# A depthwise convolution on four quarters of TensorE's array: the order of long and short products within a pair

**Profile.** How to read it: one execution, slowest core, us unless ns; L and a number is a source line. 1 busy time by engine, 2 the same in 40 slices (tenths; PEclk the granted TensorE clock), 3 DMA queues, 4 the chain that set the end, 5 groups by cost and what they waited for, 6 DMA issues and landing times.

```text
span 956.2 us, 32520 instructions
## 1 busy us (share of the span) xinstructions
PE 919.5 (96%) x13824; PEld 738.9 (77%) x13824; DVE 889.2 (93%) x1734; ACT 662.5 (69%) x1306; POOL 869.6 (91%) x716
## 2 busy tenths in 40 slices
PE   0799999999999999999999999999999999999996
PEld 0487788788888788778878888888888868878885
DVE  5799999999999999999999999999999999999953
ACT  1667767766866866876766776776786676686670
POOL 0599999999999999999999999999999999999997
PEclk9999999999999999999999999999999999999998
DMA  8869999999999999999999999999999999999745
GB/s 351 366 241 369 399 402 398 397 399 391 405 406 395 398 399 391 407 403 399 398 394 391 403 399 403 401 395 401 392 403 405 395 390 397 392 401 405 290 196 210
DMA packets 42193, 362.74 MB, mean 379 GB/s; under 512 B 5056, under 2 KB 9280, under 8 KB 9280
## 3 DMA queue, kind: packets, MB, share of 16 engines
q1 hardware_dynamic: 42048, 360.67, 94.7%
HBM read 184.49 MB, written 176.16 MB: 377 GB/s over the span
## 4 chain that ended last, share of the span: by engine, by line
PE 89%; DVE 3%; DMA 3%; POOL 2%; issue 1%; SPq 0%; POOLq 0%; ACT 0%; DVEq 0%
PE conv L362 87%; DMA x<-x_in 3%; PE averages L329 3%; DVE moments L230 2%; POOL x L473 2%; DVE t L268 1%; POOLq L58 0%; ACT L194 0%; DVE moments L249 0%; SPq L131 0%; DVE square_sum L254 0%; POOL newton_a L453 0%; DVE scratch L241 0%; SPq L151 0%; POOL rstd L455 0%
## 5 line engine op out<-in xcount | busy, mean ns | idle before, releaser
L362 PE MATMUL conv<-g,weights 64*64 64x448 f32 (+1 forms) x12288 | 915.3, 449 | 0.0
L362 PEld LDWEIGHTS conv<-g,weights 64*64 64x64 f32 x12288 | 701.6, 133 | 173.8 <-issue 82.5
L473 POOL TENSOR_TENSOR x<-x,t 128x896 f32<-128x896 f32 x384 | 796.7, 2106 | 34.3 <-DVE t L268 34.2
L201 ACT ACTIVATE g<-x,shift,rstd 128x336 f32<-128x336 f32 x1016 | 577.0, 662 | 242.9 <-DVE t L268 239.1
L268 DVE SCALAR_TENSOR_TENSOR t<-conv,bias_plus_one,g 128x896 f32<-128x896 f32 x384 | 433.0, 1128 | 42.5 <-PE conv L362 41.7
L230 DVE BATCH_NORM_STATS2 moments<-x 128x6 f32<-128x336 f32 x1024 | 447.5, 495 | 1.3 <-DMA x<-x_in 1.3
L329 PEld LDWEIGHTS averages<-moments,matrices 64*64 64x64 f32 x1024 | 57.8, 136 | 31.0 <-issue 19.6
L329 PE MATMUL averages<-moments,matrices 64*64 64x16 f32 x1024 | 50.1, 204 | 25.7 <-DVE moments L230 25.6
L183 ACT ACTIVATE weights<-taps,tap_scale 128x504 f32<-128x504 f32 x96 | 61.6, 712 | 0.0
L329 PEld LDWEIGHTS averages<-square_sum,matrices 64*64 64x64 f32 x512 | 42.3, 134 | 3.4 <-DVE square_sum L254 3.0
L329 PE MATMUL averages<-square_sum,matrices 64*64 64x16 f32 x512 | 35.8, 193 | 2.3 <-DVE square_sum L254 2.2
(11 more groups left out here) (15 smaller groups left out, 36.9 us busy)
## 6 DMA issues: line engine op xcount, KB each, us to landing
x<-x_in SPq DMA_DIRECT2D x128, 1344.0 KB, 12.1
out<-x SPq DMA_DIRECT2D x128, 1344.0 KB, 8.9
taps<-taps_in SPq DMA_DIRECT2D x32, 252.0 KB, 11.9
matrices<-matrices_in SPq DMA_DIRECT2D x1, 64.0 KB, 8.1
masks<-masks_in SPq DMA_DIRECT2D x1, 1.5 KB, 8.2
alpha<-alpha_in SPq DMA_DIRECT2D x1, 0.5 KB, 8.4
bias<-bias_in SPq DMA_DIRECT2D x1, 0.5 KB, 9.2
```

The source lines that it names most:

```text
L201: last = nc.scalar.activation(g[:, u % G_SLOTS, :, b, 1:1 + PATCHES], x[:, u % X_SLOTS, :, b, :], ACT.Identity, scale=rstd[:, u % 2, b:b + ...
L362: return nc.tensor.matmul(conv[pair % PSUM_PAIRS][into * HALF:(into + 1) * HALF, j, :, first:last], weights[inputs, u // UNITS_PER_GROUP % ...
L473: nc.gpsimd.tensor_tensor(xp, xp, tp, ALU.add).then_inc(pair_added, 1)
```

**Timings so far.**

| | before |
|---|---|
| time, median of 3 runs | 955.96 us (955.76 to 956.75) |
| the profiled execution's own time | 958.07 us |
| its span in the profile | 956.2 us |
| TensorE matmul busy | 919.5 us (96%) |
| TensorE weight load busy | 738.9 us (77%) |
| VectorE busy | 889.2 us (93%) |
| GpSimd busy | 869.6 us (91%) |
| ScalarE busy | 662.5 us (69%) |
| main DMA queue, share of 16 engines | 94.7% |
| DMA traffic | 362.74 MB, mean 379 GB/s |

**Reference program.**

```python
def _gn(v, G=32, eps=1e-5):
    g = v.reshape(B_, H_, W_, G, C_ // G)
    m = jnp.mean(g, axis=(1, 2, 4), keepdims=True)
    s = jnp.var(g, axis=(1, 2, 4), keepdims=True)
    return ((g - m) / jnp.sqrt(s + eps)).reshape(v.shape)

def conv_preact(x, kernel, alpha, bias):      # kernel: 5 x 5 x 1 x 96, depthwise
    conv = lax.conv_general_dilated(x, rhs, window_strides=(1, 1), padding='SAME',
        dimension_numbers=('NHWC', 'HWIO', 'NHWC'), feature_group_count=ch)
    gate = conv * alpha[0, 0] + bias[0, 0]
    return gate * x + x

x = x + conv_preact(_gn(x), kernel, alpha, bias)
```

**Patch.** The 16 products of a pair stay the same; their order within the pair changes. Quarters (0, 0) and (1, 0), as (input half, output half), begin with products of 448 columns, while (0, 1) and (1, 1) do both of their 224-column products; in the last third the parts are exchanged. One semaphore for the upper products becomes four, one for each output half and job, and the pair is signalled by two increments, one for each output half.

```diff
--- before.py
+++ after.py
@@ -40,6 +40,7 @@
 T_SLOTS = 3
 FIRST_IMAGES = 8
 PSUM_PAIRS = 3
+LOWER_ENDS = 2
 OWN, LEFT, RIGHT = range(3)
 SETS = 3
 WEIGHTS = SETS * HALF + HALO_PARTS
@@ -113,7 +114,7 @@
         pool_step = sem("pool_step")
         g_ready = sem("g_ready")
         g_first_ready = sem("g_first_ready")
-        half_convolved = sem("half_convolved")
+        upper_done = [[sem(f"upper_done{into}_{j}") for j in range(2)] for into in range(2)]
         half_averaged = sem("half_averaged")
         pair_convolved = sem("pair_convolved")
         pair_gated = sem("pair_gated")
@@ -177,7 +178,7 @@
                 slot = group % W_SLOTS
                 act.wait_ge(taps_loaded[slot], (group // W_SLOTS + 1) * 16)
                 if group >= W_SLOTS:
-                    act.wait_ge(pair_convolved, (group - W_SLOTS + 1) * UNITS_PER_GROUP * PAIRS)
+                    act.wait_ge(pair_convolved, (group - W_SLOTS + 1) * UNITS_PER_GROUP * PAIRS * LOWER_ENDS)
                 for variant in range(VARIANTS):
                     blocks = weights[:, slot, variant, :, FIRST:].rearrange("p c (e k) -> p c e k", k=HALF)
                     last = nc.scalar.activation(blocks[:, :, :, 0:MAIN], taps[:, slot], ACT.Copy,
@@ -262,7 +263,7 @@
 
             def gate(u, p):
                 pair = u * PAIRS + p
-                dve.wait_ge(pair_convolved, pair + 1)
+                dve.wait_ge(pair_convolved, (pair + 1) * LOWER_ENDS)
                 if pair >= T_SLOTS:
                     dve.wait_ge(pair_added, pair - T_SLOTS + 1)
                 nc.vector.scalar_tensor_tensor(
@@ -382,39 +383,35 @@
                         pe.wait_ge(pair_gated, pair - PSUM_PAIRS + 1)
 
                 if upper is not None:
-                    multiply(upper, 0, 0, 0, OWN, start=True)
+                    multiply(upper, 0, 0, 0, OWN, start=True).then_inc(upper_done[0][0], 1)
+                    multiply(upper, 1, 1, 0, LEFT, HIGH, 0, start=True)
                 if lower is not None:
-                    pe.wait_ge(half_convolved, 2 * lower + 1)
-                    multiply(lower, 0, 1, 1, OWN, stop=True)
+                    pe.wait_ge(upper_done[0][0], lower + 1)
+                    multiply(lower, 0, 0, 1, LEFT, at=-1)
+                    pe.wait_ge(upper_done[1][1], lower + 1)
+                    multiply(lower, 1, 1, 1, RIGHT, HIGH, 0)
                 if upper is not None:
+                    multiply(upper, 1, 1, 0, RIGHT, LOW, BLOCK + 1).then_inc(upper_done[1][1], 1)
+                if lower is not None:
+                    multiply(lower, 1, 1, 1, LEFT, LOW, BLOCK)
+
+                if upper is not None:
+                    multiply(upper, 1, 0, 0, OWN, start=True)
                     multiply(upper, 0, 1, 0, LEFT, start=True)
                 if lower is not None:
-                    multiply(lower, 0, 0, 1, LEFT, at=-1)
-
-                if upper is not None:
-                    multiply(upper, 1, 0, 0, OWN, start=True)
-                if lower is not None:
-                    pe.wait_ge(half_convolved, 2 * lower + 2)
-                    multiply(lower, 1, 1, 1, OWN)
-                if upper is not None:
-                    multiply(upper, 0, 1, 0, RIGHT, at=1).then_inc(half_convolved, 1)
-                if lower is not None:
                     multiply(lower, 0, 0, 1, RIGHT, stop=True)
+                    multiply(lower, 1, 1, 1, OWN, stop=True)
 
                 if upper is not None:
                     multiply(upper, 1, 0, 0, RIGHT, HIGH, 0)
+                    multiply(upper, 0, 1, 0, RIGHT, at=1).then_inc(upper_done[1][0], 1)
                 if lower is not None:
-                    multiply(lower, 1, 1, 1, RIGHT, HIGH, 0)
+                    pe.wait_ge(upper_done[0][1], lower + 1)
+                    multiply(lower, 1, 0, 1, LEFT, HIGH, -1)
+                    pe.wait_ge(upper_done[1][0], lower + 1)
+                    multiply(lower, 0, 1, 1, OWN, stop=True).then_inc(pair_convolved, 1)
                 if upper is not None:
-                    multiply(upper, 1, 1, 0, LEFT, HIGH, 0, start=True)
-                if lower is not None:
-                    multiply(lower, 1, 0, 1, LEFT, HIGH, -1)
-                if upper is not None:
-                    multiply(upper, 1, 0, 0, LEFT, LOW, BLOCK)
-                if lower is not None:
-                    multiply(lower, 1, 1, 1, LEFT, LOW, BLOCK, stop=True)
-                if upper is not None:
-                    multiply(upper, 1, 1, 0, RIGHT, LOW, BLOCK + 1).then_inc(half_convolved, 1)
+                    multiply(upper, 1, 0, 0, LEFT, LOW, BLOCK).then_inc(upper_done[0][1], 1)
                 if lower is not None:
                     multiply(lower, 1, 0, 1, RIGHT, LOW, BLOCK, stop=True).then_inc(pair_convolved, 1)
 
```

**Effect.** Run time stayed within half a per cent, up by 0.17%.

The changed kernel takes 958.52 us (median of 19 runs, 957.50 to 959.76), the kernel before 956.84 us on the same chips (19 runs, 955.76 to 958.32). The ratio is 1.0017, 95% interval 1.001 to 1.0024: a little slower, by 1.7 us, where 946 us had been forecast. The profiled execution of each has a span of 956.2 us.

A forecast was written before the change was run, and what follows sets the result against it. TensorE was taken to set the pace, with VectorE, GpSimd and transfers close behind: a group of six pairs falls from 14.2 to 14.0 to 14.1 us, 0.16 us on 60 groups, about 10 off 955.96, giving 946 us, range 937 to 957.

The forecast's parts named there:

- TensorE sets the pace, it never idles, at full clock: Steady stretch: TensorE's products are all but the whole chain, it never idles, and the granted clock is full, 2.4 GHz.
- About 130 ns of each pair are lost: TensorE, a quarter's pair: 2,347 ns by the chain against 2,220 ns of streaming, so about 130 ns lost.
- The loss is the weight loads: 57 ns each, four in 228 ns don't fit under 185: TensorE: four loads (228 ns) exceed 185 ns of short streaming; in the new order six (342 ns) fit under 370.
- The other engines allow only 10 of 50 us: All 130 ns over 384 pairs would save 50 us; VectorE, GpSimd and transfers allow 0.16 us a group, about 10 us.
- The DMA share of 1.00, feared as the limit: Transfers at 398 to 400 GB/s: if already the limit, time stays at 955 us; within 0.2% had chance 0.18.
- The way to slower that was named: TensorE's in-order queue: a load waiting for its quarter stalls others, 60 ns a pair, 23 us, 979 us; slower 0.14.

**Why the prediction was wrong.**

The forecast was 946 us (937 to 957), 1.0% faster; the change made it 0.17% slower. The main cause: in an undisturbed pair no quarter of the array ever waited for another quarter's weight loads, so there was nothing for the order to win. In both kernels a quarter starts its next record 376 ns after one of 448 columns and about 198 ns after one of 224, which makes 4 x 376 + 4 x 198 = 2,296 ns a pair, and undisturbed pairs take 2,297 to 2,299 ns in either order. With every other engine relieved (most loads cut to a sixth, statistics of half of the values, gates and adds of a part) the two orders took 950.1 and 949.3 us.

- "TensorE sets the pace, it never idles, at full clock": nearly right. Its own cadence, averaging products included, is 14,145 ns a unit of six pairs (all else relieved); the whole kernel needs 14,224. Of the 79 ns between them some 24 are two late transfers that VectorE waited for, averaged over the units, and nearly all of the rest is a loop through VectorE: its sixth gate of a unit (the gate is its one operation on a finished pair) frees the PSUM buffer of the next unit's third pair. The busy digits can't show it: the queue is held for some tens of ns while earlier records still run.
- "About 130 ns of each pair are lost": the step that failed first. It had two errors. The pair was taken as 6.82 us / 93 x 32 = 2,347 ns from a piece of the chain, but the chain names only those records that lie on it; after the change an equal piece reads 6.72 us for 61 records at an unchanged pace. The distance between the starts of two pairs is 2,298 ns, 49 less. And the streaming was taken from the difference of the mean durations (185 ns for 224 columns, 370 for 448, 2,220 for the pair), while starts are 376 and 198 ns apart. At the long records' own rate, 376 ns for 448 columns, a pair would take 4 x 376 + 4 x 188 = 2,256 ns. So 42 ns of the 130 are left; they are the 10 ns that each short record takes beyond that rate, and these don't depend on what runs beside it.
- "The loss is the weight loads: 57 ns each, four in 228 ns don't fit under 185": wrong. 57 ns was the loads' busy time over their number, and busy time is a union: it tells how loads lie in time, not what one needs. The change raised it by a tenth, to 63 ns, and moved no pair. With the other engines relieved and the short products cut to 112 columns four loads followed in 99 ns, 25 ns each on average, and that kernel took 821.6 us in the old order and 826.6 in the new.
- "The other engines allow only 10 of 50 us": the cap was never tested by a gain. It was right that VectorE, 97% busy, is close: from the first gate of a unit to the end of the sixth it needs 13,917 ns, so a faster TensorE could have won at most 0.3 us a unit, 2%. The DMA share of 1.00, feared as the limit, did not set the pace: with VectorE's statistics halved and all transfers whole a unit fell to 14,150 ns in the old order and 14,138 in the new at the same share. It showed only in single late transfers, 1.1 us in all in the steady part of the profiled execution before and 0.3 us after.
- The way to slower that was named, a load blocking the queue for 60 ns a pair (979 us), did not come: undisturbed pairs gained or lost at most 2 ns.
- The 0.17%, which the forecast did not have: units without a late transfer take 14,227 ns in place of 14,200, and 64 x 27 ns are the 1.7 us measured. With the statistics halved, which opens the loop through VectorE, the new order took 951.3 us against 952.7: no longer slower. So the loss is shown to need VectorE at its limit, and not to come from the added semaphore waits as such. What the new order changes in the loop is the end of a pair: with the other engines relieved the first gate of a unit starts 336 ns after the third pair's start, against 267. By the estimate from the rows of the loop this and VectorE's slightly longer stretch make some 45 ns a unit, more than the 27; that it is this delay that makes the loss is argued and was not tested alone, and the unit times come from one profiled execution of each kernel.

**What to carry to other kernels.**

Before reordering matmuls on a tiled array, take the distance between the starts of consecutive records in one quarter: if it equals the length for that many columns whatever runs beside it, there is nothing for an order to win. A group's busy time over its number, and a chain piece's time over its number of records, are not costs; the first is a union, the second counts only what lies on the chain. Where an engine is 97% busy behind TensorE, look once a period for the buffer that it frees last: a reordering that lets a pair end later, here by 69 ns, can then cost time although TensorE's own cadence stays. And before two kernels are compared by the mean of their periods, the few periods that a late transfer lengthened have to be set aside: here they hid most of the difference (8 ns a unit with them, 27 without).

**What the runs showed of the hardware that was not expected.**

- 64 x 64 float32 weight loads on the four quarters followed one another at 25 ns on average (99 ns for four, with the matmuls between; single ones at 6 to 40 ns), while each record lasts 133 ns.
- A quarter's records of 448 columns are 376 ns apart (0.839 ns a column), those of 224 are 198 (0.884), those of 112 are 99 (0.884), at a granted clock of 1.00. So the shorter ones take 10 and 5 ns more than the long ones' rate gives (188 and 94), which is not one fixed cost a record. Why is open; it was not tried.
- The small averaging products (16 columns, 24 records a unit) cost far more than their streaming: a unit is 14,145 ns with everything else relieved, against 6 x 2,298 = 13,788 of plain pairs, so 357 ns a unit or some 23 us of the time, and as much in the new order (14,138). The excess stands in the four pairs beside these products, 2,329 to 2,435 ns each; no run left the products out.
